# Seeding every reciprocal square root with one integer operation instead of two, in a four-layer decoder on eight cores

### What does this kernel compute?

```python
def _layernorm(x, axis=-1, eps=1e-05):
    m = jnp.mean(x, axis=axis, keepdims=True)
    v = jnp.var(x, axis=axis, keepdims=True)
    return (x - m) / jnp.sqrt(v + eps)
...
def rmsnorm(x, w, eps=NORM_EPS):
    var = jnp.mean(x * x, axis=-1, keepdims=True)
    return x * jax.lax.rsqrt(var + eps) * w
...
    x = x + _L0_attn_ref(_layernorm(x, axis=-1), L0_attn_Wq, ...)
    x = x + _L0_xattn_ref(_layernorm(x, axis=-1), ctx_1024, ...)
    x = x + _L0_ffn_ref(_layernorm(x, axis=-1), L0_ffn_weight, L0_ffn_bias)
    x = x + _L1_attn_ref(_layernorm(x, axis=-1), ...)
...
    x = x + _L3_ffn_ref(_layernorm(x, axis=-1), L3_ffn_Wr, ...)
```

### Which lines change?

The shift right by one (line 83) and the multiplication by -1 with the addition of the constant (line 85) become one instruction, which multiplies the integer bits by -0.5 and adds the same constant. The number of steps that the semaphores count goes from 8 to 7. This holds for all 20 places.

```diff
-ROOT_STEPS = 8
+ROOT_STEPS = 7
 SEED, TUNED = 0x5F1FFFF9, (0.703952253, 2.38924456)


 def inverse_root(own, v, y, a):

     dve = own.eng
-    own.done(dve.tensor_scalar(y.bitcast(I32), v.bitcast(I32), 1, None, ALU.logical_shift_right))
-    own.settle()
-    own.done(dve.tensor_scalar(y.bitcast(I32), y.bitcast(I32), -1, SEED, ALU.mult, ALU.add))
+    own.done(dve.tensor_scalar(y.bitcast(I32), v.bitcast(I32), -0.5, SEED, ALU.mult, ALU.add))
     own.settle()
```

### What did one profiled run look like?

One profiled execution on the slowest core, in us unless ns is written; L12 is line 12 of the kernel. 1 busy time (PEld: TensorE's weight loads), 2 busy tenths in 40 slices (PEclk: granted clock), 3 DMA queues, 4 the chain that ended last, 5 costly groups with the idle time before them and its releaser, 6 DMA issues. The chain is left out here.

```text
span 463.6 us, 6533 instructions; the slowest of 8 cores (451.5 to 463.6 us)
## 1 busy us (share of the span) xinstructions
PE 329.9 (71%) x2286; PEld 225.2 (49%) x2294; DVE 208.4 (45%) x707; ACT 132.3 (29%) x295; POOL 77.6 (17%) x98
## 2 busy tenths in 40 slices
PE   1699997794185883646767748699857675775896
PEld 1477774573063552413242436578732453343585
DVE  4846676567745623684542054212146333205000
ACT  2256636441011241001330231212123421122541
POOL 1411221000003000001004000094311003000393
PEclk9899999655567995685996867979978976675999
DMA  8960000000000008920000000891072000000200
GB/s 179 295 206 2 1 1 2 0 1 0 2 0 1 1 1 219 317 101 0 0 1 1 1 0 6 127 205 32 1 257 105 2 0 2 0 0 1 91 1 11
DMA packets 11504, 25.24 MB, mean 54 GB/s; under 512 B 968, under 2 KB 8400, under 8 KB 10192
## 3 DMA queue, kind: packets, MB, share of 16 engines
q1 hardware_dynamic: 11472, 24.83, 20.0%
HBM read 24.63 MB, written 0.20 MB: 54 GB/s over the span
## 5 line engine op out<-in xcount | busy, mean ns | idle before, releaser
L1575 PE MATMUL psum<-L_ffn_hT,experts_L_ffn 128*128 128x256 f32 x192 | 51.6, 416 | 2.3 <-DVE L_ffn_hidden L1649 2.0
L1575 PEld LDWEIGHTS psum<-L_ffn_hT,experts_L_ffn 128*128 128x128 f32 x192 | 39.6, 210 | 10.4 <-issue 3.8
L1563 PE MATMUL psum<-L_ffn_hidden,experts_L_ffn 128*128 128x256 f32 x128 | 32.0, 389 | 6.5 <-POOL L_ffn_hidden L1521 5.1
L1563 PEld LDWEIGHTS psum<-L_ffn_hidden,experts_L_ffn 128*128 128x128 f32 x128 | 24.7, 195 | 10.7 <-POOL L_ffn_hidden L1521 5.5
L1649 DVE TENSOR_TENSOR L_ffn_hidden<-L_ffn_gate,psum 128x512 f32<-128x512 f32 x17 | 11.7, 687 | 35.5 <-ACT L_ffn_gate L1611 35.4
L130 DVE TENSOR_TENSOR x<-x,psum 128x512 f32<-128x512 f32 (+1 forms) x8 | 4.4, 552 | 51.3 <-PE psum L1598 39.1
L1521 POOL TENSOR_TENSOR L_ffn_hidden<-L_ffn_hidden,L_ffn_spread 128x512 f32<-128x512 f32 x16 | 20.0, 1265 | 37.8 <-DMA L_ffn_spread<-scratch 28.0
L1007 DVE TENSOR_REDUCE L_attn_nmax<-psum 128x16 f32<-128x2048 f32 x9 | 20.5, 2287 | 10.0 <-PE psum L782 5.2
L1527 POOL TENSOR_TENSOR L_ffn_hidden<-L_ffn_hidden,L_ffn_spread 128x512 f32<-128x512 f32 x16 | 19.7, 1272 | 13.6 <-DMA L_ffn_spread<-scratch 13.6
L1611 ACT ACTIVATE L_ffn_gate<-psum 128x512 f32<-128x512 f32 x17 | 10.1, 597 | 40.9 <-PE psum L1575 40.9
L952 ACT ACTIVATE L_attn_p<-psum 128x1024 f32<-128x1024 f32 x18 | 17.4, 1021 | 12.2 <-PE psum L810 12.2
(11 more groups left out here) (440 smaller groups left out, 673.3 us busy)
## 6 DMA issues: line engine op xcount, KB each, us to landing
experts_L_ffn<-in_L_ffn_experts SPq DMA_DIRECT2D x4, 1536.0 KB, 18.9
L_ffn_spread<-scratch SPq DMA_DIRECT2D x8, 512.0 KB, 13.1
experts_L_ffn<-in_L_ffn_experts SPq DMA_DIRECT2D x4, 1024.0 KB, 10.8
w_L_attn<-in_L_attn SPq DMA_DIRECT2D x1, 1360.5 KB, 11.9
x<-in_x SPq DMA_DIRECT2D x4, 256.0 KB, 6.5
experts_L_ffn<-in_L_ffn_experts SPq DMA_DIRECT2D x4, 256.0 KB, 6.7
L_ffn_spread<-scratch SPq DMA_DIRECT2D x1, 1024.0 KB, 4.7
w_L_xattn<-in_L_xattn SPq DMA_DIRECT2D x1, 833.0 KB, 17.4
```

The source lines that it names most:

```text
L1563: last = pe.matmul(y_ps, piece(n, j, parts - 1), hidden[:, n % RING, j, :], start=not started, stop=(n == steps - 1 and j == PAIR - 1))
L1575: last = pe.matmul(up_ps(n, i)[:, j * S:(j + 1) * S], piece(n, j, i), hT[:], start=True, stop=True)
```

### How fast was the old version?

| | |
|---|---|
| time, median of 2 runs | 465.57 us (464.48 to 466.67) |
| the profiled execution | 465.19 us |
| its span on the slowest core | 463.6 us |
| spans of the eight cores | 451.5 to 463.6 us |
| mean granted TensorE clock of the cores | 0.801 to 0.826 |
| PE (matmul) busy on the slowest core | 329.9 us (71%) |
| DVE (VectorE) busy | 208.4 us (45%), 707 instructions |
| ACT (ScalarE) busy | 132.3 us (29%) |
| POOL (GpSimd) busy | 77.6 us (17%) |

### What happened to the run time?

New time over old: 0.9941, so faster.

The changed kernel takes 463.18 us (median of 27 runs) against 465.9 us before (median of 26). The ratio is 0.9941, with a 95% interval of 0.9928 to 0.9955: 2.75 us faster (2.1 to 3.4). In some executions of both kernels the cores of one die show a lower granted clock than the other cores and take longer (473 to 488 us in three of these 27), so every ratio in this document leaves such executions out, and the other cores are called undisturbed. The profiled execution's slowest core spans 461.4 us; before it was 463.6 us.

The account below looks back on a forecast made before the run. Between blocks a serial VectorE chain was taken to bound the kernel, with TensorE waiting. Nine sure roots (1.8 us) plus about four others made 13 x 0.20 = 2.6 us, predicting 462.9 us, range 460.0 to 465.3 us.

Parts of the forecast that it names:

- The price of a root, 0.20 us: In each root, one VectorE instruction and one wait fewer; the new instruction, priced at line 85's 0.17 us, saves 0.20 us.
- Nine roots: Roots at attention, feed-forward and cross attention blocks and line 1705, inside TensorE's waits: surely on the path, 9 x 0.20 = 1.8 us.
- the four that were expected besides: Of eleven other roots, about four count: another cross attention, the quantised linear, first and last scales of layer 0.
- the four head norms of layer 0: Head norm roots run beside matmuls of other work and should give little.
- The latent norm: Its root runs beside matmuls of other work and should give little.
- The forecast's way to the other side: Dense stretches: shorter waits lower TensorE's granted clock; 1% less over 330 us busy costs about 3.3 us, time near 466.3 us.
- The forecast's arithmetic: Over the whole kernel, 13 roots on the path each get 0.20 us shorter: 13 x 0.20 = 2.6 us.

### Why was the prediction right in its time, and where its steps failed?

The main cause of the outcome is the one that was forecast: each reciprocal root is one dependent VectorE instruction shorter, and at most of the places behind it another engine stands idle until it is done. Eleven of the 20 roots gave 0.20 or 0.21 us each, about 2.3 us. The kernel went from 465.9 to 463.18 us, ratio 0.9941 (0.9928 to 0.9955), so 2.75 us; 462.9 us was forecast, with a range of 460.0 to 465.3 us. Step by step:

**The price of a root, 0.20 us, is shown.** From the seed of one root to that of the next, six stretches got shorter by 0.20 or 0.21 us (medians of the cores): the early and late scales and the last head norm of layer 0, the quantised linear, and the attention and cross attention of layer 1. The late scales' went from 32.57-32.62 to 32.36-32.39 us over all eight cores. Together they are 1.2 us. Five further roots, ahead of layer 2's attention and of layer 3's attention, second norm, cross attention and feed-forward, got 0.20 or 0.21 us shorter from the seed to TensorE's first matmul on the scaled rows (2.41 to 2.44 us before, 2.21 to 2.24 us after), on every core and with TensorE idle ahead of it. Together they are 1.0 us. With one integer instruction put back behind the new seed, the six stretches and the five distances were those of before within 0.02 us, so it is the number of dependent instructions and not the form of the seed that counts. The -0.5 costs no more than the -1: 0.17 us.

**The count of the roots was partly wrong, and its misses cancel.** Nine roots were taken as sure, because TensorE waits behind them and the seed lies inside the wait. Three of them gave nearly nothing. Ahead of layer 1's feed-forward VectorE's next step waits for a fill by GpSimd, so the root had slack: VectorE's idle time grew from 0.25 to 0.46 us, and TensorE's wait stayed at 4.40 us. Ahead of layer 2's cross attention and feed-forward the scaled rows took 0.73 and 0.84 us instead of 0.60 us beside fills of GpSimd, so TensorE started 0.06 us sooner and 0.03 us later. The nine gave 1.2 us instead of 1.8 us. Of the four that were expected besides, three gave 0.20 us each; the first scales of layer 0 can't be judged, as their stretch differs by more than 2 us between cores. The forecast put the four head norms of layer 0 beside the path. That holds for three, whose stretches stayed at 13.57, 13.23 and 9.77 us. It fails for the fourth, which gave 0.21 us, and the early scales of the cross attention, not among the roots that were named, gave 0.21 us as well. The latent norm gave nothing that shows: its stretch was 42.1 to 43.0 us before and 41.7 to 43.4 us after, and TensorE's first matmul on its result started without idle time in both.

**The clock was named as a risk, with the wrong sign.** The forecast's way to the other side was that shorter waits lower TensorE's clock by 1% and cost 3.3 us. What happened in the profiled execution is the reverse: behind the root of layer 2's cross attention all eight cores needed 29.5 to 29.6 us before, and seven of eight 26.3 to 26.5 us after, because the granted clock went from 0.50 to 1.00 three us sooner. That is 15 times the 0.20 us that the root lost. It shows again in other kernels: with roots of the changed kernel from there on, and longer ones only earlier, seven of eight cores took 26.3 to 26.4 us; with one instruction put back in every root, the six undisturbed cores took 29.5 to 29.6 us. The metric doesn't show it there, because it is the slowest core that sets the time, and that core stayed at 29.6 us. Before, the slowest core needed 29.6, 66.4 and 32.2 us behind the roots of layer 2's cross attention, layer 2's feed-forward and layer 3's cross attention; after, the slowest needed 29.6, 66.3 and 32.3 us. With the slow pattern of the clock in these three on both, the difference of their spans is 463.6 - 461.4 = 2.2 us, near the 2.3 us counted root by root less the 0.3 us of a new pause (below).

**That the time came out so well is partly chance.** Kernels with 9, 8, 7, 6, 5 and 4 instructions per root (those below seven leave out the second Newton step) took 466.4, 465.9, 463.2, 455.9, 450.5 and 449.7 us. The forecast's arithmetic gives 2.6 us for every step; the steps were 0.5, 2.7, 7.3, 5.4 and 0.8 us. The change is the one step at which arithmetic and chip agree. From seven to six instructions the local gains add up to 2.8 us, and the rest of the 7.3 us lies in stretches whose clock changes: the mean stretch of layer 2's feed-forward fell from 64.5 to 61.9 us, where TensorE got its rows 0.4 us sooner. With four more instructions in each of twelve roots the local cost was 9.3 us, and the slowest undisturbed cores spanned 463.5 to 464.6 us, 2 to 3 us more than with the change. The Trainium skill, in "TensorE: Matmul & The Clock Gate", section "What's actually happening", says that the gate has two levels only and that the number of matmuls at the low one varies between runs of one kernel with its phase at the start. The traces of the kernel before and of the changed kernel agree: 0.50 and 1.00, with values between them only where a stretch holds a change. In other executions disturbed cores also showed 0.81. The traces also agree that the work alone doesn't fix the moment: with one instruction put back at layer 2's cross attention only, five cores of one execution took 29.6 to 29.7 us and three 26.5 us, with TensorE busy for 5.54 us of the same 7 us on a core of each kind. The five had seen the clock fall at most 1.34 us behind the root's seed, the three at least 1.51 us behind it.

**What stays open.** The local gains are 2.3 us, and a new pause of VectorE ahead of layer 3's second norm, whose cause no run shows, takes 0.3 us back. The measured 2.75 us (2.1 to 3.4) leave up to 1 us that the clock or the first two roots can have given; no run separates these. That only the slow pattern of the clock counts for the slowest core was seen in one execution of each kernel.

### What carries over to other kernels?

A chain of tiny dependent VectorE instructions costs its start-to-start distance (0.20 us here for 0.17 us of work), and one instruction less is worth that at every place where the next engine waits for this chain and for nothing else. That an engine waits, and that the chain lies inside its wait, is not enough: layer 1's feed-forward had both and gave nothing, as a fill of GpSimd ended later than the root. So ask what the first step behind the chain waits for. The distance from a marker instruction of the chain to the next engine's first instruction, on every core, is the way to see it; the totals of the waits also hold what happened ahead of the chain. Where TensorE's clock changes between its levels in a kernel, a forecast by durations holds for one step and not for the next, and the range should come from the spread of such stretches between cores, 3 to 4 us each here.

### What did the runs show of the hardware?

- 0.2 us can move 3 us. Behind layer 2's cross attention the stretch took 26.3 to 26.5 us where the clock fell at least 1.31 us behind the root's seed (seven instructions in the root), and 29.6 us where it fell at 1.27 or 1.28 us. Earlier roots set this too: with one more instruction in all other roots and none there, the clock fell at 1.00 to 1.21 us, and the stretch took 29.8 to 29.9 us on all six undisturbed cores.
- A small integer instruction of VectorE can be three times as long while GpSimd works. The seed on 128x12 took 0.53 us while GpSimd made its casts and 0.17 us otherwise, and four additional ones beside casts and fills took 3.47 us against 0.80 us, so four more instructions lengthened this stretch by 3 us. The Trainium skill, in "SBUF — State Buffer", section "Who interferes with whom", says that VectorE and GpSimd share one pair of ports as an exclusive lock and that `tensor_scalar` can run in a mode that takes it. The trace agrees with that; that it is the port was not tested by moving GpSimd's work.
